# Gathers that pass over the edges of the other block

## The chip, the cores and the metric

The kernel runs on one core of one Trainium2 chip. The metric is the device time of one execution in microseconds (us), the median of the runs shown; lower is better.

## The reference

Four graph layers run one after the other over 6,250 nodes of 256 features and 106,250 edges that are sorted by destination. Each layer is followed by a residual and a layer norm.

```python
x = _layernorm(x + gat(x, W, att_src, att_dst) + bias)              # attention layer
x = _layernorm(x + relu(layernorm(mlp(x + segment_sum(x[src], dst)) + x)))
x = _layernorm(x + gat(relu(gat(x, ...)), ...))                     # two attention layers
x = _layernorm(x + segment_sum((x @ Wr[type])[type, src] * w, dst)) # 16 relations
# gat: h = x @ W;  a = leaky_relu(a_src[src] + a_dst[dst])
#      out = segment_sum(softmax_over_dst(a) * h[src], dst)
```

So five times in an execution a row of a table is needed for each of the 106,250 edges and has to be summed into the row of the edge's destination: three times with attention weights, once plain, once with an edge weight.

## The kernel before

The nodes are cut into 49 blocks of 128, the sorted edges into 831 tiles of 128. A tile whose edges belong to two blocks is visited twice, once for each block, so that a walk over all edges has 831 + 48 = 879 steps, filled up to 885 = 59 batches of K = 15. A step has one tile and one block. `lay_out_walk` works out on the chip which tile and block each step has, gathers the tiles' edges, and leaves for each step a column of 128 numbers in tables that stay in SBUF: the row to gather (`g.rows`, `g.rel_rows`), the place of the destination in the block (`g.place`), the edge weight, and what the attention needs of segment boundaries. A place below 0 or above 127 is an edge of the other block; the comparison against 0 to 127 then gives it an all-zero line in the one-hot matrix, and its gathered row adds nothing.

In an aggregation GpSimd (POOL) starts one indirect DMA for each step: 128 indices, one to a partition, fetch 128 rows from DRAM into one of 15 places of one of three slots (`G`). The functions are `aggregate_attention` (used three times, tags a0, a2, a3; gather at L716, rows of 268 floats) and `aggregate` (twice, tags a1 and a4; gather at L1067, rows of 256 floats). Their `gather` does the same for a batch: wait until the slot is free (`summed`), copy the batch's 15 columns of indices to `idx` (L712, L1063), wait for that copy, issue 15 gathers. Three batches are the body of a hardware loop.

DVE makes the one-hot of each step from `g.place` (L833, L1092, L1096), PE multiplies it with the gathered rows (L788, L1081), DVE adds the product to the block's sums (L852, L1112). In the attention DVE also works out the softmax maxima of the next batch (L879 to L972), ACT takes the exponentials (L816) and scales the rows, 60 instructions a batch (L821). The slot's rows are overwritten by the scaled ones in place. The order on each engine is written out by hand and tied by semaphores.

The layout of the walk stands at the start: DVE does a chain of small instructions, each waiting for the one before (`w.step`), after the edge tiles have come in (L302 to L341); PE and ACT then turn the seven arrays (L257, L270).

Of the kernel before, what the change touches and what calls it, by code (L numbers as in the profile page):

```python
# [17 lines left out]
FP32 = mybir.dt.float32  # L18
# [3 lines left out]
ALU = mybir.AluOpType  # L22
# [4 lines left out]
P = 128  # L27
NODES, EDGES, DIM = 6250, 106250, 256
HEADS, CH = 4, 64
RELS = 16  # L30
BLOCKS = -(-NODES // P)
LAST = NODES - (BLOCKS - 1) * P
PADN = BLOCKS * P
# [3 lines left out]
K = 15  # L37
BATCHES = -(-STEPS // K)
STEPP = BATCHES * K
CHUNKS = -(-STEPP // P)  # L40
CPAD = CHUNKS * P
SLOTS = 3
# [8 lines left out]
NOWHERE = 1 << 20  # L51
# [5 lines left out]
def flat(ap):  # L57

    return ap.rearrange("p a b -> p (a b)")
# [38 lines left out]
def lay_out_walk(nc, sem, g, src, dst, etype, weight):  # L98
# [6 lines left out]
    with Memory(nc) as sb:  # L105
# [13 lines left out]
        sid = sb.sb("w_sid", [P, CHUNKS], FP32)  # L119
# [8 lines left out]
        mrow = sb.sb("w_mrow", [P, CHUNKS, P + 1], FP32)  # L128
        dlb = sb.sb("w_dlb", [P, CHUNKS, P], BF16)
        small = sb.sb("w_small", [P, 3, CHUNKS], FP32)  # L130
        diags = sb.sb("w_diags", [P, 2, P], FP32)
        along = sb.sb("w_along", [P, 2, STEPP], FP32)
        on_first = sb.sb("w_on_first", [P, 1], FP32)
# [10 lines left out]
        with nc.Block() as block:  # L144
# [129 lines left out]
            def _(dve):  # L274
                w = Own(own)
# [30 lines left out]
                rows_a, rel_a, place_a, w_a, foll_a, st_a, end_a = (arr[:, a] for a in range(NARR))  # L306
# [14 lines left out]
                for c in range(CHUNKS):  # L321
                    w.step(dve, dve.tensor_scalar(place_a[:, c, :], dsts[:, c, :], tid_f[:, c:c + 1],
                                                  None, ALU.add))
                w.step(dve, dve.tensor_copy(w_a, roww[:, :, :]))

                w.step(dve, dve.tensor_scalar(dlb[:, :, :], place_a, -1.0, float(P), ALU.max, ALU.min))

# [275 lines left out]
def aggregate_attention(nc, sem, g, tag, first=False):  # L603
# [12 lines left out]
    with Memory(nc) as sb:  # L616
# [49 lines left out]
        def all_batches(eng, turn):  # L666

            with eng.Fori(0, LOOPS) as i:
                for b in range(SLOTS):
                    turn(i * SLOTS + b, i, b)  # L670
            for b in range(PEELED):
                turn(LOOPS * SLOTS + b, LOOPS, b)
# [24 lines left out]
        with nc.Block() as block:  # L697

            @block.gpsimd
            def _(pool):  # L700
                pool.sem_inc(summed, FREE)
                pool.sem_inc(added, OHS)
                pool.sem_inc(t01_ok, 1)
                pool.sem_inc(node_ok, 1)
                pool.sem_inc(diag_ok, 1)
                pool.memset(idx[:, :, :], 0).then_inc(begun, 1)  # L706
                pool.wait_ge(begun, 1)

                def gather(q, i, b):

                    pool.wait_ge(summed, q * K + K)
                    pool.tensor_copy(idx[:, b, :], g.rows[:, bass.ds(q * K, K)]).then_inc(idx_ok, 1)  # L712
                    pool.wait_ge(idx_ok, q + 1)
                    pool.sem_inc(begun, 1)
                    for k in range(K):
                        pool.indirect_dma_start(  # L716
                            out=G[:, b, k, :], out_offset=None, in_=g.table,
                            in_offset=bass.IndirectOffsetOnAxis(ap=idx[:, b, k:k + 1], axis=0))\
                            .then_inc(rows_in[b], 16)

                all_batches(pool, gather)
# [304 lines left out]
def aggregate(nc, sem, g, tag, table, rows, weights):  # L1026

    OHS = RING
    with Memory(nc) as sb:
        G = sb.sb(f"{tag}_rows", [P, SLOTS, K, DIM], FP32)  # L1030
        idx = sb.sb(f"{tag}_idx", [P, SLOTS, K], U32)
        onehot = sb.sb(f"{tag}_onehot", [P, OHS, P], FP32)
        p_sum = sb.ps(f"{tag}_psum", [P, OHS, 512])
        idx_ok, begun = sem(f"{tag}_idx_ok"), sem(f"{tag}_begun")
        rows_in = [sem(f"{tag}_rows_in{b}") for b in range(SLOTS)]
        onehot_ok = sem(f"{tag}_onehot_ok")
        summed = sem(f"{tag}_summed")
        added = sem(f"{tag}_added")
        FREE = SLOTS * K
        AHEAD = OHS - 1  # L1040
        LOOPS = (BATCHES - 1) // SLOTS
        PEELED = BATCHES - LOOPS * SLOTS

        def all_batches(eng, turn):
            with eng.Fori(0, LOOPS) as i:
                for b in range(SLOTS):
                    turn(i * SLOTS + b, i, b)
            for b in range(PEELED):
                turn(LOOPS * SLOTS + b, LOOPS, b)

        with nc.Block() as block:  # L1051

            @block.gpsimd
            def _(pool):
                pool.sem_inc(summed, FREE)
                pool.sem_inc(added, OHS)
                pool.memset(idx[:, :, :], 0).then_inc(begun, 1)  # L1057
                pool.wait_ge(begun, 1)

                def gather(q, i, b):  # L1060

                    pool.wait_ge(summed, q * K + K)
                    pool.tensor_copy(idx[:, b, :], rows[:, bass.ds(q * K, K)]).then_inc(idx_ok, 1)  # L1063
                    pool.wait_ge(idx_ok, q + 1)
                    pool.sem_inc(begun, 1)
                    for k in range(K):
                        pool.indirect_dma_start(  # L1067
                            out=G[:, b, k, :], out_offset=None, in_=table,
                            in_offset=bass.IndirectOffsetOnAxis(ap=idx[:, b, k:k + 1], axis=0))\
                            .then_inc(rows_in[b], 16)  # L1070

                all_batches(pool, gather)

            @block.tensor
            def _(pe):
                def turn(q, i, b):
                    pe.wait_ge(rows_in[b], i * (16 * K) + 16 * K)
                    for k in range(K):
                        pe.wait_ge(onehot_ok, q * K + k + 1)
                        pe.wait_ge(added, q * K + k + 1)  # L1080
                        nc.tensor.matmul(p_sum[:, k % OHS, 0:DIM], onehot[:, k % OHS, :],  # L1081
                                         G[:, b, k, :], start=True, stop=True).then_inc(summed, 1)

                all_batches(pe, turn)

            @block.vector
            def _(dve):
                def make_onehot(q, k):
                    s = q * K + k
                    dve.wait_ge(summed, s + (FREE - OHS + 1))  # L1090
                    if weights is None:
                        dve.tensor_scalar(onehot[:, k % OHS, :], g.iota_f[:, :],  # L1092
                                          g.place[:, bass.ds(s, 1)], None, ALU.is_equal)\
                            .then_inc(onehot_ok, 1)
                    else:
                        dve.tensor_scalar(onehot[:, k % OHS, :], g.iota_f[:, :],  # L1096
                                          g.place[:, bass.ds(s, 1)], weights[:, bass.ds(s, 1)],
                                          ALU.is_equal, ALU.mult).then_inc(onehot_ok, 1)

                def turn(q, i, b, last=False):  # L1100
                    _, blk = nc.values_load_multi_w_load_instructions(
                        g.block_of[0:1, bass.ds(q * K, K)], engines=[ENG.DVE], min_val=0,
                        max_val=BLOCKS - 1, skip_runtime_bounds_check_because=SKIP)
                    for k in range(K):
                        if not last or k + AHEAD < K:
                            make_onehot(q, k + AHEAD)
                        s = q * K + k
                        dve.wait_ge(summed, s + (FREE + 1))

                        dve.wait_ge(added, s + OHS)  # L1110
                        acc = flat(g.sums[:, bass.ds(blk[k], 1), 0:DIM])
                        dve.tensor_tensor(acc, acc, p_sum[:, k % OHS, 0:DIM], ALU.add)\  # L1112
                            .then_inc(added, 1)

                dve.memset(g.sums[:, :, :], 0.0)
                dve.drain()
                dve.wait_ge(added, OHS)
                for k in range(AHEAD):
                    make_onehot(0, k)
                with dve.Fori(0, LOOPS) as i:  # L1120
                    for b in range(SLOTS):
                        turn(i * SLOTS + b, i, b)
                for b in range(PEELED):
                    turn(LOOPS * SLOTS + b, LOOPS, b, last=b == PEELED - 1)
# [573 lines left out]
def graph_layers(nc, a, out, stages=99):  # L1698
    with Memory(nc) as sb, Memory(nc) as attention:
        used = []  # L1700

        def sem(name):
# [3 lines left out]
        g = Kept(nc, sb, attention)  # L1706
        todo = [
            lambda: lay_out_walk(nc, sem, g, a["src"], a["dst"], a["edge_type_16"],
                                 a["edge_weight1"]),
            lambda: load_nodes(nc, sem, g, a["x"]),  # L1710
# [62 lines left out]
```

## Time and profile before

| | us |
|---|---|
| median of 3 runs | 7697.8 |
| lowest and highest run | 7691.99 and 7698.43 |
| span of the profiled execution, first to last instruction | 7682.0 |

The page and the trace are of one profiled execution, whose span is the last line of the table; its own time outside the span is not listed apart from the runs, which lie 10.0 to 16.4 us above it. Of the span the engines are busy: PE 61%, DVE 57%, ACT 40%, POOL 56%. These are averages over stages of very different kinds: the layout (to about 106 us), the first projection, the walk a0 (230 to 1480), its finish, the walk a1 (1668 to 2820), the perceptron, the walks a2 (3099 to 4302) and a3 (4489 to 5695), the relation products (to about 6440), the walk a4 (6441 to 7594), the last norm.

### The profile page before, as it was taken

Reading aid. Unit: us, or ns where it says so; the run is one execution under the profiler, and the core shown is the slowest. Engines: PE = TensorE matmul, PEld = TensorE weight load, DVE = VectorE, ACT = ScalarE, POOL = GpSimd, SP = SyncE. Lnnn points to the kernel's source line nnn. Section 1 sums busy time; section 2 is a strip of 40 time slices with the busy share of each in tenths; the row PEclk is TensorE's granted clock in tenths of the full one; section 3 lists DMA queues with packets and bytes.
Section 4 is the critical chain, followed back from the end, with each engine's and each line's share of the span. In section 5 each row is a group of like instructions: output and inputs, shape, how many; then the busy total and the mean of one; then the engine's idle time right before and its main releaser. Section 6 shows DMA issues by size and latency. Waiting matters only on the chain. (4 is left out here: it accounts for less than half of the span.)

```text
span 7682.0 us, 110208 instructions
## 1 busy us (share of the span) xinstructions
PE 4715.6 (61%) x17128; PEld 3388.6 (44%) x17129; DVE 4411.7 (57%) x15315; ACT 3094.4 (40%) x11987; POOL 4304.1 (56%) x4756
## 2 busy tenths in 40 slices
PE   4566666604444447577777557777769996444442
PEld 2444444403333336344444334444448885333332
DVE  1577777774444447677777657777771112444445
ACT  1566666600000004577777447777753331000000
POOL 0566666427777750677777247777740003777774
PEclk9677767757766768677777677777779998776776
DMA  3444444423333321444444344444445444333333
GB/s 110 148 144 143 144 144 141 120 89 101 101 101 101 101 77 54 130 129 128 127 129 128 104 126 132 126 129 127 130 115 171 166 165 128 101 101 101 101 100 89
DMA packets 448014, 922.12 MB, mean 120 GB/s; under 512 B 84248, under 2 KB 270885, under 8 KB 447621
## 3 DMA queue, kind: packets, MB, share of 16 engines
q0 software_dynamic: 213072, 598.43, 28.1%
q1 hardware_dynamic: 234565, 320.40, 12.6%
q14 instruction: 353, 2.89, 0.1%
q8 instruction: 24, 0.39, 0.0%
HBM read 725.98 MB, written 168.54 MB: 116 GB/s over the span
## 5 line engine op out<-in xcount | busy, mean ns | idle before, releaser
L716 POOL DMA_INDIRECT sb_a_rows<-gat_rows,sb_a_idx x2655 | 2542.2, 958 | 898.9 <-issue 752.2
L821 ACT ACTIVATE sb_a_rows<-sb_a_rows,sb_a_ex 128x65 f32<-128x65 f32 x10620 | 2563.6, 335 | 5.7
L788 PE MATMUL ps_a_psum<-sb_a_rows,sb_a_onehot 128*128 128x268 f32 x5310 | 2107.4, 546 | 422.7 <-DVE sb_a_onehot L833 259.1
L1081 PE MATMUL ps_a_psum<-sb_a_rows,sb_a_onehot 128*128 128x256 f32 x3540 | 1076.5, 473 | 1413.4 <-DMA sb_a_rows<-node_rows,sb_a_idx 781.0
L788 PEld LDWEIGHTS ps_a_psum<-sb_a_rows,sb_a_onehot 128*128 128x128 f32 x5310 | 1276.9, 263 | 1006.2 <-DVE sb_a_onehot L833 616.8
L1081 PEld LDWEIGHTS ps_a_psum<-sb_a_rows,sb_a_onehot 128*128 128x128 f32 x3540 | 827.1, 243 | 1662.8 <-issue 1407.7
L1112 DVE TENSOR_TENSOR sb_sums<-sb_sums,ps_a_psum 128x256 f32 x1770 | 741.4, 419 | 878.7 <-PE ps_a_psum L1081 868.0
L833 DVE TENSOR_SCALAR sb_a_onehot<-sb_iota_f,sb_place 128x128 f32<-128x128 f32 x2655 | 784.7, 296 | 681.2 <-issue 597.7
L852 DVE TENSOR_TENSOR sb_sums<-sb_sums,ps_a_psum 128x268 f32 x2478 | 1067.8, 431 | 68.1 <-PE ps_a_psum L788 25.8
L1067 POOL DMA_INDIRECT sb_a_rows<-relation_rows,sb_a_idx x885 | 841.4, 951 | 299.3 <-issue 237.3
L1067 POOL DMA_INDIRECT sb_a_rows<-node_rows,sb_a_idx x885 | 840.2, 949 | 299.3 <-issue 237.3
L761 PE MATMUL ps_a_pnode<-sb_scores,sb_a_turned 128*128 x2655 | 351.5, 193 | 575.9 <-DVE sb_a_turned L874 287.9
L1247 PE MATMUL ps_rel_py<-sb_rel_w,sb_rel_xt 128*128 128x256 f32 x3136 | 686.5, 380 | 0.0
L1247 PEld LDWEIGHTS ps_rel_py<-sb_rel_w,sb_rel_xt 128*128 128x128 f32 x3136 | 593.5, 190 | 78.9
L761 PEld LDWEIGHTS ps_a_pnode<-sb_scores,sb_a_turned 128*128 128x128 bf16 x2655 | 268.2, 101 | 731.6 <-issue 664.4
L1057 POOL MEMSET sb_a_idx<- 128x45 uint32 x2 | 0.3, 138 | 944.8 <-ACTq L1051 944.8
L1547 ACT ACTIVATE sb_mlp_zt<-ps_mlp_pt 128x256 f32<-128x256 f32 x49 | 18.1, 380 | 1212.5 <-PE ps_mlp_pt L1503 1212.0
L1166 ACT ACTIVATE sb_end_std<-sb_end_std 128x7 f32<-128x7 f32 x7 | 1.5, 208 | 1236.0 <-DVE sb_end_std L1153 1236.0
L816 ACT ACTIVATE sb_a_ex<-sb_a_alpha 128x124 f32<-128x124 f32 x177 | 54.3, 307 | 1092.8 <-DVE sb_a_alpha L962 1092.8
L1096 DVE TENSOR_SCALAR sb_a_onehot<-sb_iota_f,sb_place,sb_edge_w 128x128 f32<-128x128 f32 x885 | 315.7, 357 | 174.6 <-issue 174.6
L1269 ACT ACTIVATE sb_rel_out<-ps_rel_py 128x512 f32<-128x512 f32 x392 | 234.0, 597 | 441.6 <-PE ps_rel_py L1247 441.6
L706 POOL MEMSET sb_a_idx<- 128x45 uint32 x3 | 0.4, 140 | 667.3 <-POOLq L1744 480.9
(198 smaller groups left out, 3789.6 us busy)
## 6 DMA issues: line engine op xcount, KB each, us to landing
relation_rows<-sb_rel_out SPq DMA_DIRECT2D x98, 1024.0 KB, 4.4
sb_a_turned<-edge_to_node SPq DMA_DIRECT2D x118, 480.0 KB
sb_a_rows<-gat_rows,sb_a_idx POOLq DMA_INDIRECT x2655
sb_a_places<-places_in_block SPq DMA_DIRECT2D x59, 480.0 KB
edge_to_node<-sb_a_turned SPq DMA_DIRECT2D x59, 480.0 KB
gat_rows<-sb_p_rows SPq DMA_DIRECT2D x21, 938.0 KB, 4.3
sb_f_own_rows<-gat_rows SPq DMA_DIRECT2D x21, 938.0 KB
sb_a_rows<-node_rows,sb_a_idx POOLq DMA_INDIRECT x885
```

Source lines behind the costliest of these rows:

```text
L716: pool.indirect_dma_start(out=G[:, b, k, :], out_offset=None, in_=g.table, in_offset=bass.IndirectOffsetOnAxis(ap=idx[:, b, k:k + 1], axis ...
L761: last = nc.tensor.matmul(p_node[:, k * 6 * HEADS:(k + 1) * 6 * HEADS], turned01[:, k * P:(k + 1) * P], g.scores[:, bass.ds(blk[k], 1), :, ...
L788: nc.tensor.matmul(p_sum[:, k % OHS, 0:ROW], onehot[:, k % OHS, :], G[:, b, k, :], start=True, stop=True).then_inc(summed, 1)
L821: last = act.activation(part, part, ACT.Copy, scale=ex[:, b, k * HEADS + h:k * HEADS + h + 1])
L833: dve.tensor_scalar(onehot[:, k % OHS, :], g.iota_f[:, :], g.place[:, bass.ds(s, 1)], None, ALU.is_equal)\
L852: dve.tensor_tensor(acc, acc, p_sum[:, k % OHS, 0:ROW], ALU.add)\
L1067: pool.indirect_dma_start(out=G[:, b, k, :], out_offset=None, in_=table, in_offset=bass.IndirectOffsetOnAxis(ap=idx[:, b, k:k + 1], axis=0))\
L1081: nc.tensor.matmul(p_sum[:, k % OHS, 0:DIM], onehot[:, k % OHS, :], G[:, b, k, :], start=True, stop=True).then_inc(summed, 1)
L1096: dve.tensor_scalar(onehot[:, k % OHS, :], g.iota_f[:, :], g.place[:, bass.ds(s, 1)], weights[:, bass.ds(s, 1)], ALU.is_equal, ALU.mult).t ...
L1112: dve.tensor_tensor(acc, acc, p_sum[:, k % OHS, 0:DIM], ALU.add)\
L1247: last = self.nc.tensor.matmul(self.p_y[:, n % self.BANKS, r * DIM:(r + 1) * DIM], self.xT[:, self.BUF[k], f * P:(f + 1) * P], self.w3[:, ...
L1269: act.activation(self.out[:, n * self.PAIR:(n + 1) * self.PAIR, :] .rearrange("p r d -> p (r d)"), self.p_y[:, n % self.BANKS, :], ACT.Copy)\
```

## The change

The layout gets six more DVE instructions. They mark the places that are not in 0 to 127, keep the marks of the steps from 45 (= SLOTS × K) on, multiply them by 1,048,576 and add the result to both index tables, for the edges 1 to 127 of every tile (edge 0 keeps its index). Each of the gathers of the walks gets a bound, the last row of its table, and the flag that an index above the bound is no error: for such an index nothing is to be copied, and the slot keeps what an earlier batch has left there.

```diff
+        away = sb.sb("w_away", [P, CHUNKS, P], FP32)
+        late = sb.sb("w_late", [P, CHUNKS], FP32)
...
                 w.step(dve, dve.tensor_copy(w_a, roww[:, :, :]))
+
+                w.step(dve, dve.tensor_scalar(away[:, :, :], place_a, 0.0, float(P - 1), ALU.max,
+                                              ALU.min))
+                w.step(dve, dve.tensor_tensor(away[:, :, :], place_a, away[:, :, :], ALU.not_equal))
+                w.step(dve, dve.tensor_scalar(late[:, :], sid[:, :], float(SLOTS * K), float(NOWHERE),
+                                              ALU.is_ge, ALU.mult))
+                w.step(dve, dve.tensor_tensor(
+                    away[:, :, :], away[:, :, :],
+                    late[:, :].unsqueeze(2).to_broadcast([P, CHUNKS, P]), ALU.mult))
+                w.step(dve, dve.tensor_tensor(rows_a[:, :, 1:], rows_a[:, :, 1:],
+                                              away[:, :, 1:], ALU.add))
+                w.step(dve, dve.tensor_tensor(rel_a[:, :, 1:], rel_a[:, :, 1:],
+                                              away[:, :, 1:], ALU.add))
...
                         pool.indirect_dma_start(
                             out=G[:, b, k, :], out_offset=None, in_=g.table,
+                            bounds_check=PADN - 1, oob_is_err=False,
...
                         pool.indirect_dma_start(
                             out=G[:, b, k, :], out_offset=None, in_=table,
+                            bounds_check=RELS * PADN - 1, oob_is_err=False,
```

The order of instructions changes at one place. On DVE, in the layout, these rows stood after the arrays have been filled (`sb_x` is the room that holds the seven arrays and the tiles, `sb_w_roww` the gathered weights, `sb_w_dlb` the places in bf16):

```order
L324 COPY sb_x<-sb_w_roww 128x896
L326 TENSOR_SCALAR sb_w_dlb<-sb_x 128x896
L328 TENSOR_TENSOR sb_x<-sb_x 128x896
L329 MEMSET sb_w_mrow 128x7
L330 TENSOR_SCALAR sb_w_mrow<-sb_x 128x7x128
```

In the changed kernel, with its own line numbers:

```order
L326 COPY sb_x<-sb_w_roww 128x896
L328 TENSOR_SCALAR sb_w_away<-sb_x 128x896
L330 TENSOR_TENSOR sb_w_away<-sb_x,sb_w_away 128x896
L331 TENSOR_SCALAR sb_w_late<-sb_w_sid 128x7
L333 TENSOR_TENSOR sb_w_away<-sb_w_away,sb_w_late 128x896
L336 TENSOR_TENSOR sb_x<-sb_x,sb_w_away 128x7x127
L338 TENSOR_TENSOR sb_x<-sb_x,sb_w_away 128x7x127
L341 TENSOR_SCALAR sb_w_dlb<-sb_x 128x896
L343 TENSOR_TENSOR sb_x<-sb_x 128x896
L344 MEMSET sb_w_mrow 128x7
L345 TENSOR_SCALAR sb_w_mrow<-sb_x 128x7x128
```

Six rows are put in ahead of the places' copy; the rest keeps its order. On POOL the rows of a batch of the walk a1 are the same in both kernels but for their line numbers; in the changed kernel they read:

```order
L1079 COPY sb_a_idx<-sb_src_rows 128x15
L1080 REGISTER_ALU
L1083 DMA sb_a_rows<-node_rows,sb_a_idx 128x256 x15
L1078 ISA
L1079 ISA
```

What this view leaves out are register moves. In the built program each of the 375 gathers that carry a bound (25 batch bodies of 15) has one ahead of it on POOL, which puts the bound into a register; the kernel before has none there.

## Rows read from the trace of the kernel before

**Rows 1.** Busy time by engine in the walks a1, a2, a3, a4, a0 (core 0)
```profile
core 0: us, PE busy (x) PEld busy (x) DVE busy (x) ACT busy (x) POOL busy (x), PEclk, DMA share, GB/s
1668.00:2820.00 1152.00, 525.35 (x1740) 409.01 (x1740) 529.41 (x1746) 0.00 (x0) 852.20 (x943) 0.69 0.35 101
3099.00:4302.00 1203.00, 863.11 (x2857) 551.10 (x2857) 872.70 (x3443) 881.42 (x3558) 855.28 (x943) 0.72 0.45 127
4489.00:5695.00 1206.00, 858.62 (x2858) 551.64 (x2859) 878.27 (x3444) 858.21 (x3540) 858.10 (x943) 0.72 0.45 127
6441.00:7594.00 1153.00, 532.44 (x1740) 404.63 (x1740) 558.83 (x1746) 0.00 (x0) 853.28 (x943) 0.70 0.35 100
230.00:1480.00 1250.00, 820.41 (x2803) 537.88 (x2804) 901.35 (x3431) 843.06 (x3477) 863.69 (x940) 0.72 0.50 145
```
**Rows 2.** POOL in order of time around a batch's end in a1
```profile
2016.85 0.95 POOL L1067 DMA_INDIRECT sb_a_rows<-node_rows,sb_a_idx  x1 [0.30 <-issue]
2018.10 0.94 POOL L1067 DMA_INDIRECT sb_a_rows<-node_rows,sb_a_idx  x1 [0.30 <-issue]
2019.04 0.20 POOL L1063 COPY sb_a_idx<-sb_src_rows 128x15 uint32 x1
2020.06 0.97 POOL L1067 DMA_INDIRECT sb_a_rows<-node_rows,sb_a_idx  x1 [0.81 <-POOL sb_a_idx L1063]
```
**Rows 3.** Who waited for whom, longest in total, whole execution
```profile
PE ps_a_psum L1081 <- DMA sb_a_rows<-node_rows,sb_a_idx: 781.0, 59, 171.1
PE ps_a_psum L1081 <- DMA sb_a_rows<-relation_rows,sb_a_idx: 631.8, 59, 28.3
...
POOL sb_a_idx L712 <- PE ps_a_psum L788: 151.4, 88, 4.3
```
**Rows 4.** L1067 and L716, all gathers of the walks
```profile
L1067 POOL DMA_INDIRECT sb_a_rows<-node_rows,sb_a_idx x885: 942/946/1008, 1668.6 to 2818.5; - x177
L1067 POOL DMA_INDIRECT sb_a_rows<-relation_rows,sb_a_idx x885: 942/946/1031, 6441.5 to 7592.5; - x177
...
L716 POOL DMA_INDIRECT sb_a_rows<-gat_rows,sb_a_idx x2655: 942/946/1382, 230.1 to 5677.2; - x190
```
**Rows 5.** L816, one exponential a batch: a0, then a2, then a3
```profile
L816 ACT ACTIVATE sb_a_ex<-sb_a_alpha x57: 306/307/308, 257.2 to 1462.6; 128x124 f32<-128x124 f32 x57
...
L816 ACT ACTIVATE sb_a_ex<-sb_a_alpha x59: 306/307/308, 3126.8 to 4301.9; 128x124 f32<-128x124 f32 x59
...
L816 ACT ACTIVATE sb_a_ex<-sb_a_alpha x59: 306/307/308, 4515.9 to 5694.5; 128x124 f32<-128x124 f32 x59
```
**Rows 6.** DVE in order of time, layout
```profile
48.71 0.17 DVE L320 TENSOR_SCALAR sb_w_tid_f<-sb_w_bcol 128x7 f32<-128x7 f32 x1
48.91 2.22 DVE L322 TENSOR_SCALAR sb_x<-sb_x,sb_w_tid_f 128x128 f32<-128x128 f32 x7
51.17 0.63 DVE L324 COPY sb_x<-sb_w_roww 128x896 f32<-128x896 f32 x1
51.83 0.63 DVE L326 TENSOR_SCALAR sb_w_dlb<-sb_x 128x896 bf16<-128x896 f32 x1
52.49 1.09 DVE L328 TENSOR_TENSOR sb_x<-sb_x 128x896 f32<-128x896 f32 x1
```
**Rows 7.** POOL's sequencer: register instructions (L1045), then L1063 in 2007 to 2008
```profile
L1045 POOLq MOVE  x2: 38/38/38, 1667.3 to 6440.1; - x2
...
L1063 POOLq FUSED_REGOPS  x1: 37/37/37, 2007.2 to 2007.2; - x1
```
**Rows 8.** The layout's gathers: rows of 385 and of 128 words
```profile
L178 POOL DMA_INDIRECT sb_w_rowi<-edge_table,sb_w_tid x7: 946/947/1101, 24.8 to 39.9; - x7
...
L180 POOL DMA_INDIRECT sb_w_roww<-weight_table,sb_w_tid x7: 941/944/947, 26.2 to 41.2; - x7
```
**Rows 9.** POOL's copy of 15 columns of indices
```profile
L1063 POOL COPY sb_a_idx<-sb_src_rows 128x15 uint32 x57 | 11.8, 207 | 0.5 <-POOL sb_a_idx L1057 0.4
```

## The prediction

> **What bounds the kernel now.** I read the stages first (busy time by engine), since the whole span mixes nine of them. In the walks a1 and a4 PE and DVE are busy under half of 1,152 us, ACT not at all, and the DMA engines 35% [rows 1]. POOL shows 852 us, and the order of time says why that is full: each gather takes 0.95 us, the next begins 0.30 us after it "on issue", and at a batch's end a copy of 0.20 and a gap of 0.81 come in [rows 2]. So a batch takes 15 gathers at 1.25 us and some 0.8 more, 19.56 us, and 59 batches 1,154 us: the whole stage. The waits agree: PE waits for rows to land in every one of the 59 batches of either walk [rows 3], and POOL never waits for PE there. **a1 and a4 are bound by POOL's issue of 885 gathers each.**
>
> In the attention walks POOL has the same 885 gathers at the same duration [rows 4], so its own pace is the same 19.56 us a batch. But the exponentials, one a batch, come every (1462.6 − 257.2) / 56 = 21.5 us in a0, 1175.1 / 58 = 20.26 in a2 and 1178.6 / 58 = 20.32 in a3 [rows 5], and POOL waits there for PE to free a slot, 151.4 us over 88 batches [rows 3]. **a0, a2 and a3 are bound by the chain of DVE, PE and ACT**; POOL has 0.7 to 0.8 us to spare a batch in a2 and a3, some 50 ns a gather, and 1.9 us in a0, 130 ns a gather. A gather that gets up to 50 ns longer costs nothing there, and one that gets shorter brings nothing.
>
> **What is skipped.** A walk gathers 885 × 128 = 113,280 rows for 106,250 edges. Of the 7,030 others 308 are edge 0 of a tile or lie ahead of step 45. That leaves 6,722, which stand in 97 of the 885 steps: 5,960 in 91 steps at block borders, 65 on average, and 762 in the six filling steps. That is 5.9%, 7.6 rows a gather on average. All 885 gathers are still issued. The bytes of 5.9% of the rows are saved on DMA engines that are 35 to 50% busy [rows 1], behind a generator that sets the pace: nothing.
>
> **Part 1, the layout.** Six DVE instructions in a chain that PE, ACT and SP wait for. The clamp is like L326, 0.63 us; the comparison, the product and the two sums like L328, 1.09 each; the factor like L320, 0.17; each starts some 0.04 after the one before [rows 6]. 0.63 + 4 × 1.09 + 0.17 + 6 × 0.04 = **+5.4 us**, all of it on the path.
>
> **Part 2, a register move ahead of each gather.** Such a move took 38 ns. POOL's sequencer works ahead: the register instruction that belongs to the copy at 2019.04 ran at 2007.2, nine gathers earlier [rows 2, 7]. So 14 of a batch's 15 moves lie under the running gathers. The first stands behind the wait for the copy, in the gap of 0.81. 118 batches of a1 and a4 × 38 ns = **+4.5 us**; in the attention it lies in the slack. If the cover fails, see the third rival.
>
> **Part 3, what a bounded gather takes.** No row shows one. The comparison adds work for every one of 128 indices, and a skipped row saves some.
> - The comparison: the low end is one more column of indices in a pass that runs anyway. POOL's copy of 15 columns takes 207 ns [rows 9], so 14 ns a column. The high end is one more pass of its own, 207 ns. I am nearer the low end, because no instruction is added: load, compare, select, three columns' worth, 41 ns.
> - The saving: at the low end nothing, as a skipped index must be read and compared too. At the high end all of a gather's 946 ns [rows 4] is per row, 7.4 ns each, 56 ns a gather. I take a third, 2.5 ns a row, 19 ns a gather, because gathers of rows of 385 and of 128 words take 947 and 944 ns [rows 8]: size is no part of it, so much must be fixed.
>
> Net +22 ns a gather. In a1 and a4 1,770 × 22 ns = **+39 us**. In the attention 15 × 22 = 0.33 us a batch, under the slack: 0.
>
> A rule of the Trainium skill weighs against any effect per row: "DMA: Bandwidth & Descriptors", section "Anatomy of one DMA — SWDGE (gpsimd) path", calls descriptor generation a small, variable part of which much can be emitted before it shows. By that rule part 3 would be zero and the sum +10 us, the first rival. The trace has only gathers of 128 rows, so no row of it can decide this.
>
> **Sum:** 5.4 + 4.5 + 39 = +49 us. Against the profiled span 7682.0 → 7731; the median lies 15.8 above that span, so **7747 us**, 0.6% slower. With net 5 to 50 ns a gather the forecast's own range is 7717 to 7796. What a measurement of this kernel can tell from no change is about 0.2%, 15.4 us.
>
> **Rivals.**
> - *Nothing per gather* (chance 0.22). The comparison is hidden and a skipped row costs as much as a gathered one. For: 942 and 946 ns as minimum and median [rows 4] read like a fixed piece of work. Against: an added function that costs nothing in the very loop it stands in. +9.9 us, 7708. That the chip does not skip at all gives the same time.
> - *Skipped rows are saved and the comparison is free* (0.32): **the time falls.** The place is POOL in a1 and a4, since there nothing else is near the bound. 6,722 × 7.4 ns = 50 us a walk at most, 99 in two, 0 in the attention. With +9.9: 7697.8 − 89 = 7608 at most; at half the price 7658. It decides from the point where a skipped row saves more than 17 times what a comparison costs, as there are 16.9 indices to each skipped one. For: 7.4 ns a row is a plausible piece of work for two descriptors built one by one. Against: that ratio.
> - *The moves are not covered* (0.04). Then 1,770 × 38 ns = 67 us in place of 4.5: 7809. Against: the lead of nine gathers [rows 2, 7].
> - *A dear check* (0.09), another way through the generator. At net +100 ns: 177 us in a1 and a4, and in a2 and a3 15 × 0.1 − 0.76 = 0.74 us over the slack × 118 = 87: 7972. At the high end, net +180: 319 + 229 + 44 (a0) + 9.9, near 8300.
>
> **How the numbers follow.** The forecast, a check that costs a little more than the skips return, gets 0.33; it is the likeliest by a hair, as the ratio of 17 speaks for it. Slower by over 0.2%: 0.33 + 0.04 + 0.09 = 0.46. Within 0.2%: 0.22. Faster: 0.32. The range reaches over all of the faster rival, to 7600, and up to 7900, which takes in the uncovered moves and leaves out most of the dear check. It is wide because two signs hold most of the chance.
>
> **What the profile would show.** Right: a median of 955 to 995 ns for L1083 where L1067 had 946, or a gap above 0.30; a1 and a4 some 20 us longer each; a2 and a3 unchanged within 5 us; fewer waits of POOL for PE in them; fewer bytes on POOL's queue by 5.9%. The gap behind the copy goes from 0.81 to 0.85. The faster rival: the same 942 as minimum for full gathers, and 97 shorter ones a walk, by up to half. The first rival: 946 everywhere. What would make me wrong above all is the unit price of a comparison: 1 ns for each of 128 indices is 227 us in a1 and a4.

## The result and the profile after

The changed kernel takes 7807.7 us (median of 4 runs, 7806.5 to 7810.0) against 7694.9 us for the kernel before on the same chip (7685.4 to 7698.4). The ratio is 1.015, with an interval of [1.0135, 1.0164]: 113 us slower. I had forecast slower, by 49 us.

The bytes say that the change does what it claims. In the page of the changed kernel the queue of POOL's gathers moves 563.18 MB where it moved 598.43, with exactly as many packets as before, 213,072:

```profile
DMA packets 448017, 886.89 MB, mean 114 GB/s; under 512 B 92298, under 2 KB 279280, under 8 KB 447621
...
q0 software_dynamic: 213072, 563.18, 26.5%
```

6,722 rows × (3 × 1,072 + 2 × 1,024 bytes) is 35.4 MB; 35.25 are gone. Where the time went stands in the busy time by engine of the walks a1, a2, a3, a4 and a0, the same columns as [rows 1]:

```profile
1672.00:2875.00 1203.00, 532.15 (x1740) 418.01 (x1740) 531.67 (x1746) 0.00 (x0) 899.95 (x943) 0.68 0.32 91
3149.00:4375.00 1226.00, 865.74 (x2871) 553.75 (x2871) 877.03 (x3462) 889.67 (x3593) 905.13 (x943) 0.71 0.43 119
4555.00:5780.00 1225.00, 875.50 (x2871) 558.16 (x2871) 879.20 (x3461) 866.60 (x3575) 904.01 (x943) 0.69 0.43 119
6518.00:7723.00 1205.00, 523.66 (x1740) 393.26 (x1740) 561.43 (x1746) 0.00 (x0) 901.72 (x943) 0.71 0.32 91
237.00:1490.00 1253.00, 827.65 (x2815) 541.67 (x2816) 907.83 (x3454) 846.71 (x3493) 910.28 (x943) 0.71 0.49 139
```

POOL's column grew by 48 us in a1 and a4, those of the other engines hardly at all. The instructions of the gathers of the plain walks (L1083) and of the attention (L731), each with the register move ahead of it on POOL's sequencer, as duration minimum/median/maximum:

```profile
L1083 POOLq MOVE  x1770: 29/29/38, 1671.5 to 7710.3; - x197
L1083 POOL DMA_INDIRECT sb_a_rows<-node_rows,sb_a_idx x885: 995/1002/1055, 1672.3 to 2873.8; - x177
L1083 POOL DMA_INDIRECT sb_a_rows<-relation_rows,sb_a_idx x885: 995/1002/1087, 6518.6 to 7721.9; - x177
...
L731 POOL DMA_INDIRECT sb_a_rows<-gat_rows,sb_a_idx x2655: 995/1002/1495, 237.9 to 5761.0; - x190
```

The minimum went from 942 to 995 and the median from 946 to 1002 [rows 4]. No gather is as short as the shortest before, though 97 a walk have up to 127 of their 128 rows passed over. I sorted the 885 gathers of a1 by the number of rows that each passes over, which follows from the inputs: the mean is 1.003 us for the 788 that pass over none, 1.003 for the others, 1.00 for the eight that pass over 127. **The bound has a fixed price, about 54 ns a gather, and a row passed over returns nothing of it.** From the first gather of a1 to the last is 1201.5 us against 1149.9, in a4 1203.3 against 1151.0: +103.9 us.

The batch's end in a1, POOL in order of time:

```profile
2017.07 1.00 POOL L1083 DMA_INDIRECT sb_a_rows<-node_rows,sb_a_idx  x1 [0.30 <-issue]
2018.07 0.21 POOL L1079 COPY sb_a_idx<-sb_src_rows 128x15 uint32 x1
2019.16 1.03 POOL L1083 DMA_INDIRECT sb_a_rows<-node_rows,sb_a_idx  x1 [0.87 <-POOL sb_a_idx L1079]
2020.49 1.00 POOL L1083 DMA_INDIRECT sb_a_rows<-node_rows,sb_a_idx  x1 [0.30 <-issue]
```

Between gathers the gap is still 0.30, as in [rows 2]: 14 of 15 moves are covered. Behind the copy it is 0.87 instead of 0.81.

The attention walks grew as well. From the first gather of a2 to the first of a3 is 1406.1 us (before 1389.2), from there to a4 1963.3 (before 1952.5): +27.7 us where I had 0. One exponential a batch again, a2 and a3:

```profile
L832 ACT ACTIVATE sb_a_ex<-sb_a_alpha x59: 306/306/308, 3177.0 to 4366.2; 128x124 f32<-128x124 f32 x59
...
L832 ACT ACTIVATE sb_a_ex<-sb_a_alpha x59: 306/306/308, 4583.0 to 5771.2; 128x124 f32<-128x124 f32 x59
```

That is 20.50 and 20.49 us a batch, where it was 20.26 and 20.32 [rows 5]. POOL's own batches in a2 now take 20.4 to 20.7 us, each of them. POOL waits for a slot in all attention walks together 38.6 us instead of the 151.4 of [rows 3], and all of it is in a0; in a2 and a3 it waits for nothing:

```profile
POOL sb_a_idx L727 <- PE ps_a_psum L804: 38.6, 22, 3.8
```

The six instructions of the layout, DVE in order of time:

```profile
50.53 0.63 DVE L326 COPY sb_x<-sb_w_roww 128x896 f32<-128x896 f32 x1
51.19 0.63 DVE L328 TENSOR_SCALAR sb_w_away<-sb_x 128x896 f32<-128x896 f32 x1
51.85 1.09 DVE L330 TENSOR_TENSOR sb_w_away<-sb_x,sb_w_away 128x896 f32<-128x896 f32 x1
52.98 0.17 DVE L331 TENSOR_SCALAR sb_w_late<-sb_w_sid 128x7 f32<-128x7 f32 x1
53.19 1.09 DVE L333 TENSOR_TENSOR sb_w_away<-sb_w_away,sb_w_late 128x896 f32<-128x896 f32 x1
54.31 1.08 DVE L336 TENSOR_TENSOR sb_x<-sb_x,sb_w_away 128x889 f32<-128x889 f32 x1
55.43 1.08 DVE L338 TENSOR_TENSOR sb_x<-sb_x,sb_w_away 128x889 f32<-128x889 f32 x1
56.55 0.63 DVE L341 TENSOR_SCALAR sb_w_dlb<-sb_x 128x896 bf16<-128x896 f32 x1
```

From L328 to L341 are 5.36 us, for 5.4 forecast. The first gather of a0 comes 7.8 us later, at 237.9 us for 230.1.

### The profile page after: what moved, and what is told of

Same layout as the page of the kernel before. It is cut to its first block and busy times, and to the rows that moved or that the text cites. A ratio compares the mean times of both kernels' runs of the same rounds, so it can differ in the third digit from the quotient of the medians.

```text
span 7808.1 us, 114639 instructions
## 1 busy us (share of the span) xinstructions
PE 4727.0 (61%) x17128; PEld 3389.7 (43%) x17129; DVE 4418.0 (57%) x15321; ACT 3094.7 (40%) x11987; POOL 4539.4 (58%) x4756
## 3 DMA queue, kind: packets, MB, share of 16 engines
q0 software_dynamic: 213072, 563.18, 26.5%
## 5 line engine op out<-in xcount | busy, mean ns | idle before, releaser
L731 POOL DMA_INDIRECT sb_a_rows<-gat_rows,sb_a_idx x2655 | 2682.9, 1010 | 910.4 <-issue 746.7
L1083 POOL DMA_INDIRECT sb_a_rows<-relation_rows,sb_a_idx x885 | 889.7, 1005 | 303.3 <-issue 240.0
L1083 POOL DMA_INDIRECT sb_a_rows<-node_rows,sb_a_idx x885 | 888.0, 1003 | 303.1 <-issue 237.9
```

The lines of the kernel that those rows point to most:

```text
L731: pool.indirect_dma_start(out=G[:, b, k, :], out_offset=None, in_=g.table, bounds_check=PADN - 1, oob_is_err=False, in_offset=bass.Indirec ...
L1083: pool.indirect_dma_start(out=G[:, b, k, :], out_offset=None, in_=table, bounds_check=RELS * PADN - 1, oob_is_err=False, in_offset=bass.In ...
```

## The experiments

Times are medians; "before" is the kernel before on the same chip in the same series, 7693.7 us in the first four, 7685.1 in the next four, 7687.4 in the last two.

**The bound alone.** The diff is the kernel before plus

```diff
+                            bounds_check=PADN - 1, oob_is_err=False,      # L716
+                            bounds_check=RELS * PADN - 1, oob_is_err=False,  # L1067
```

> The kernel before with the bound on every gather and no index over the end, so that nothing is skipped and the layout is as before. Theory A (the bound costs each gather a fixed 53 to 56 ns in the descriptor generator, and skipped rows return nothing): gathers of a1 and a4 at a median of 1002 ns, each of these walks 52 us longer than before, the whole 7695 + 104 + a few us = about 7802. Theory B (the check costs more, and the skips of the changed kernel gave a part back, at my 2.5 ns a row 19 ns a gather): gathers near 1021 ns here, about 7835 us.

Measured: 7828.5 us, ratio 1.0178 [1.0161, 1.0195]; gathers 994/998/1057 ns. The walks a1 and a4, first to last gather, 1198.8 and 1201.0 us. With nothing to pass over, a gather is no longer than in the changed kernel, which theory B needed. The whole is even 20 us above the changed kernel, 26 above what theory A gave. The interval overlaps with that of the changed kernel, [1.0135, 1.0164], by a hair. The two profiled spans are only 7.6 us apart; in them the first gather of a0 comes 6.9 us earlier here, and from there to a1 it takes 10.7 us longer. Why the medians are 20 us apart stays open but for a part, under what was not expected.

**Nearly everything passed over.** The changed kernel with

```diff
-                w.step(dve, dve.tensor_tensor(away[:, :, :], place_a, away[:, :, :], ALU.not_equal))
+                w.step(dve, dve.tensor_scalar(away[:, :, :], away[:, :, :], 0.0, None, ALU.is_ge))
```

> The changed kernel, but from step 45 on the edges 1 to 127 of every tile get an index over the end. It leaves out nearly all gathered rows, 106,680 of 113,280 a walk, and works on with what the slots hold. Theory A: a gather is still 1002 ns and the time within 10 us of the changed kernel's 7808, with far fewer bytes on POOL's queue. Theory B (a skipped row saves time): at 2.5 ns a row gathers 317 ns shorter from step 45 on, near 690 ns, and a1 and a4 bound by something else, at least 250 us shorter each than in the changed kernel.

This kernel leaves out nearly all rows that its sums need, so only its time counts. Measured: 7807.9 us, ratio 1.0151 [1.0134, 1.0168]. The gathers of a1, and the busy time by engine in a1 (columns as in [rows 1]: the last two numbers are the DMA engines' share and GB/s):

```profile
L1083 POOL DMA_INDIRECT sb_a_rows<-node_rows,sb_a_idx x885: 994/998/1060, 1668.8 to 2868.0; - x177
...
1669.00:2870.00 1201.00, 524.28 (x1740) 409.01 (x1740) 529.61 (x1746) 0.00 (x0) 897.30 (x943) 0.69 0.04 6
```

The traffic is almost gone, 6 GB/s where the changed kernel moves 91, and walk and total stand still. Theory B is dead. So is any account by bandwidth: these walks go at the pace of 885 gather instructions, whatever they move.

**One register for the bound.** The changed kernel with

```diff
+                bound = pool.to_reg((PADN if tag[1] in "023" else RELS * PADN) - 1)
...
-                            bounds_check=PADN - 1, oob_is_err=False,
+                            bounds_check=bound, oob_is_err=False,
```

and the same in `aggregate`.

> The changed kernel, but the bound is moved into a register once a walk instead of ahead of each gather. Theory A: gathers stay at 1002 ns; only the move behind the wait for the index copy goes, 118 x 29 ns = 3 us, so 7800 to 7808. Theory C (it is the moves that cost, the sequencer feeds a gather only after its move): gathers or gaps shorter by 29 ns or more, at 1,770 gathers at least 51 us less, 7757 or below.

Measured: 7791.1 us, ratio 1.0128 [1.0111, 1.0145]. The gathers stay at 995/1002/1057 ns, so the moves are not the price. But the gap behind the copy is back at 0.81:

```profile
2017.37 0.22 POOL L1083 COPY sb_a_idx<-sb_src_rows 128x15 uint32 x1
2018.40 1.03 POOL L1087 DMA_INDIRECT sb_a_rows<-node_rows,sb_a_idx  x1 [0.81 <-POOL sb_a_idx L1083]
```

a1 and a4 are 4.0 and 4.7 us shorter than in the changed kernel, 68 and 80 ns for each of 59 batches. The exposed move costs more than twice its own 29 ns. a2 and a3 are each 3.5 to 7 us shorter too, measured from first gather to first gather. In all it is 17 us where theory A gave 3, and far from the 51 or more of theory C.

**The layout alone.** The changed kernel without bounds, the factor `float(NOWHERE)` set to 0.0.

> The six DVE instructions of the layout alone, with a factor of 0 so that no index changes, and no bound on the gathers. All theories: 5.4 us on the path of the layout, 7700 us, which a measurement of this kernel can hardly tell from before; the trace shows the first gather of a0 5 to 6 us later.

Measured: 7692.9 us, ratio 1.0000 [0.9991, 1.0010]. First gather of a0 at 236.6 us, for 230.1 before. But a1 begins earlier than before, at 1665.9 us for 1668.6: a0, whose gathers nobody touched, is 9.2 us shorter here (1429.3 for 1438.5, first gather to first gather of a1). This is more than scatter. In the five kernels here whose layout has the six instructions this stretch takes 1429.3 to 1435.0 us, in the seven whose layout has not, 1436.0 to 1445.2. So what the layout adds comes back in a0, and the 4.1 us that a0 gains in the changed kernel are of this kind. Why, no run shows. The total can't tell 5.4 us from nothing: its interval reaches 8 us to either side.

**The bound on the plain walks alone**, on L1067 only.

> The kernel before, the bound only on the gathers of a1 and a4 (L1067), nothing over the end. Theory A (a fixed price of 52 to 56 ns a gather, and some 65 ns more in the gap behind the index copy): each of the two walks 51 us longer, a0, a2 and a3 as before, about 7694 + 103 = 7797 us.

Measured: 7781.0 us, ratio 1.0126 [1.0109, 1.0143], +96 us. Gathers 995/1002/1063; a1 and a4 1201.1 and 1204.6 us; from the first gather of a2 to that of a3 1386.1 us and from there to a4 1952.4, as before. The two walks pay what theory A gave them; the whole is 7 us less than its 103.

**The bound on the attention alone**, on L716 only.

> The kernel before, the bound only on the gathers of the attention walks (L716). My prediction's slack of 50 ns a gather would give 0 to 8 us. Theory A, with the slack now seen as 0.70 to 0.76 us a batch and the price 15 x 0.053 + 0.065 = 0.86 us a batch: POOL becomes the bound of a2 and a3, (0.86 - 0.73) x 118 = 15 us, up to 28 us if every part of POOL's lead at the start is lost too; a0 unchanged within its scatter of 9 us. 7694 + 15 to 28 = 7709 to 7722 us, and no wait of POOL for PE in a2 and a3.

Measured: 7718.5 us, ratio 1.0046 [1.0029, 1.0063], +33 us, with no wait of POOL for PE in a2 and a3. The sections of a2 and a3 are 17.2 and 13.0 us longer than before, a0's 3.0. This is a little more than the top of theory A, and rules out the 0 to 8 us of my prediction's slack. Together with the 96 us of the plain walks it makes 129, of the 135 that the bound on all gathers costs.

**The flag.** The bound alone on every gather with `oob_is_err=True`.

> As the run with the bound alone on every gather, but with the flag that an index over the bound is an error. Theory A1 (the comparison with the bound costs the 53 ns): same as the run with the bound alone, gathers near 1000 ns, 7828 us. Theory A2 (it is the passing over without error that costs, another way through the generator): gathers at 946 ns and 7694 to 7705 us.

Measured: 7859.7 us, ratio 1.0228 [1.0211, 1.0245]. With the error flag a gather takes 1,012 ns:

```profile
L1068 POOL DMA_INDIRECT sb_a_rows<-node_rows,sb_a_idx x885: 1007/1012/1072, 1671.9 to 2883.1; - x177
```

The whole is 32 us above theory A1. No index is over the bound here, so nothing fails: the flag alone costs some 12 ns a gather on top of the bound's 54. A2 is out, as the price comes with the bound in either mode. What inside a gather takes the 54 ns, the comparison or something else that a bound brings, no run shows.

**Indices a batch ahead.** The kernel before, no bounds. This is the idea that the reading of the stages suggests in place of the change: shorten POOL's batch.

```diff
+                def copy_indices(n, j, m):
+                    if not isinstance(j, int) or j:
+                        pool.wait_ge(rows_in[m], j * (16 * K))
+                    pool.tensor_copy(idx[:, m, :], rows[:, bass.ds(n * K, K)]).then_inc(idx_ok, 1)
+
+                copy_indices(0, 0, 0)
+
                 def gather(q, i, b, last=False):
                     pool.wait_ge(summed, q * K + K)
-                    pool.tensor_copy(idx[:, b, :], rows[:, bass.ds(q * K, K)]).then_inc(idx_ok, 1)
                     pool.wait_ge(idx_ok, q + 1)
                     pool.sem_inc(begun, 1)
                     for k in range(K):
+                        if k == K // 2 and not last:
+                            copy_indices(*after(i, b))
```

The same stands in the attention's `gather`. The first three batches are written out, so that no wait has a value of zero. The copy for the next batch now comes half a batch ahead of its first gather.

> The kernel before without bounds, but POOL copies the indices of batch q+1 in the middle of batch q's gathers, so that no gather waits for a fresh copy. Theory A says that a1 and a4 are bound by POOL's own pace and nothing else: the gap of 0.81 us behind the copy should shrink to about 0.30, 0.5 us a batch, 59 x 0.5 = 30 us in each of a1 and a4, and nothing in the attention walks, which the chain of DVE, PE and ACT binds: 7694 - 59 = 7635 us. Against it: if the rows' landing or PE bound these walks, no change.

Measured: 7599.3 us, ratio 0.9891 [0.9874, 0.9907]. POOL around the copy:

```profile
2015.91 0.95 POOL L1094 DMA_INDIRECT sb_a_rows<-node_rows,sb_a_idx  x1 [0.30 <-issue]
2016.85 0.21 POOL L1082 COPY sb_a_idx<-sb_src_rows 128x15 uint32 x1
2017.22 0.97 POOL L1094 DMA_INDIRECT sb_a_rows<-node_rows,sb_a_idx  x1 [0.16 <-POOL sb_a_idx L1082]
```

Copy and gap now take 0.37 us together, hardly more than the 0.30 that stands between two gathers anyway. The batch is 18.88 us instead of 19.52, from first gather to first gather, and a1 and a4 are 37.5 us shorter each, 1112.4 and 1113.5. The attention sections are 3 and 6 us shorter, where I expected nothing. In all it is 86 us where I had 59: the gap went to 0.16, not to 0.30.

**The change on top of that.** The changed kernel with the same edit.

> The changed kernel (six layout instructions, indices over the end, bound on every gather) with the indices copied one batch ahead. Theory A (a fixed price of about 55 ns a gather, paid only where POOL sets the pace): against the index-ahead kernel without bounds, 7599 us, +5.4 for the layout, +1770 x 0.055 = 97 in a1 and a4; in a2 and a3 POOL's batch is now 15 x 1.305 + 0.2 = 19.8 us, under the 20.3 of the others, so the 24 to 28 us that the attention paid go away: 7599 + 103 = 7702 us. If the attention pays its share whatever POOL's pace is: 7730.

Measured: 7696.1 us, ratio 1.001 [1.000, 1.0019] to before, 96.7 us above the index-ahead kernel without the change, which ran in another series (the medians of before are 2.3 us apart). The gathers of the two plain walks:

```profile
L1110 POOL DMA_INDIRECT sb_a_rows<-node_rows,sb_a_idx x885: 994/998/1076, 1666.1 to 2824.5; - x177
L1110 POOL DMA_INDIRECT sb_a_rows<-relation_rows,sb_a_idx x885: 994/998/1111, 6445.3 to 7604.6; - x177
```

1158.4 and 1159.3 us, +46 each against the kernel with indices ahead. The sections of a2 and a3 are 1389.6 and 1955.8 us, as in the kernel before, with bounded gathers, and 3.6 and 9.2 above the index-ahead kernel. POOL waits for a slot again in a2 and a3, 26.9 and 33.6 us, where the index-ahead kernel waits 71.4 and 71.7. So most of what the attention paid goes away once POOL's batch is shorter than that of the others; 12.8 us stay, and of these no run shows the cause.

**Without the filling steps.** The index-ahead kernel, whose last batch of each walk issues 9 gathers for its 9 real steps, with the waits for its rows shortened to match.

```diff
+FILL = STEPP - STEPS
...
-                    for k in range(K):
+                    for k in range(K - FILL if last else K):
...
+                    filling = FILL if isinstance(q, int) and q == BATCHES - 1 else 0
-                    pe.wait_ge(rows_in[b], i * (16 * K) + 16 * K)
+                    pe.wait_ge(rows_in[b], i * (16 * K) + 16 * (K - filling))
```

> The index-ahead kernel without bounds, and without the gathers of the six filling steps (nothing real is left out: those steps add zeros). Theory A (POOL's time goes by the number of gathers, not of rows): six gathers of 1.25 us fewer at the end of a1 and of a4, 7.5 us each, nothing in the attention: 7599 - 15 = 7584 us. They hold 762 of the 6,722 rows that the change passes over. If the number of gathers did not matter: 7599.

DVE's wait in the attention is shortened in the same way. Measured: 7581.0 us, ratio 0.9862 [0.9845, 0.9878]. a1 and a4, first to last gather, 1105.5 and 1107.3 us, 6.9 and 6.2 shorter. Leaving out six gathers of 885 in each walk returns 18 us in all; passing over a seventeenth of all rows returned next to nothing. It is the fastest kernel here, 106 us under the kernel before and 227 under the changed one, by the medians of the series.

## Why the prediction was right in sign and wrong in size

**What bounds the kernel**: right, and shown. The kernel that moves 6 GB/s in a1 takes as long as the one that moves 91, and shortening POOL's batch by 0.64 us shortened a1 and a4 by 37.5 us each, 59 times that.

**Part 1**: right in size, 5.36 us for 5.4. That all of it is on the path is not borne out: the kernel with the layout alone reached a1 no later than the kernel before.

**Part 2**: the cover holds, 14 of 15 moves cost nothing; that the 15th costs 38 ns was too little, it is 60 to 80. Taking it away returned 8.7 us in a1 and a4, for the 4.5 forecast.

**Part 3** is the first step that failed, in both of its terms. The bound, which I priced as a comparison, costs 54 ns, not 41, and the third of the per-row share that I gave back for skips, 19 ns, is zero. The reason that I gave against a per-row saving was in my hands: row size did not matter, and minimum and median stood 4 ns apart. I still took a third, as a middle between two ends. With 54 ns instead of 22: 1,770 × 54 = 96 us for 39. The rule of the Trainium skill that I weighed, "DMA: Bandwidth & Descriptors", section "Anatomy of one DMA — SWDGE (gpsimd) path", that much can be emitted before descriptor generation shows, would have made the whole part zero. For the share per row the measurement came out so: 127 rows passed over did not shorten a gather of 1,002 ns (998 in the run that passes nearly everything over). That fewer descriptors were built is not shown, as the packets stayed the same. For the bound it did not come out so: its 54 ns were paid in full.

**The slack of the attention** is the second. I read 0.7 to 0.8 us a batch off the pace of the exponentials, or 50 ns a gather, and put the price there at nothing. What POOL had to spare stands in its waits for a slot. In the kernel before, a2 and then a3:

```profile
  PE ps_a_psum L788: 31.1, 21
...
  PE ps_a_psum L788: 31.9, 23
```

That is 63.0 us in 118 batches, 0.53 a batch. With 22 ns a gather it would still have held. At 15 × 54 + 65 = 875 ns a batch it did not: 118 × 0.875 = 103 us against 63 us of waits leaves 40, and from first gather to last a2 and a3 grew by 22.3 and 17.6 us. POOL waits for nothing there any more and became the bound of both. Not all of the 40 us reach the stages: the last exponential of such a walk came 17.4 us after POOL's last gather in a2, and comes 10.2 after it now. 27.7 us were paid in the changed kernel, and 30.2 in these two stages (33 in all) in the run with the bound on the attention alone. The formula of my last rival, price minus slack, gives (0.875 − 0.76) × 118 = 14 us with the slack that I had read.

A first gather of a0 that comes 7.8 us later, plain walks 103.9 and attention 27.7 make 139.4. Against it stand 4.1 us in a0, and 9.2 between the last gathers of a1 and a4 and what follows them, 7.4 of which are explained in the last section. The 126.1 us that are left are the difference of the two profiled spans. The medians lie 113 apart. In the changed kernel each run is 1.8 us above its span, and in the kernel before, where the record lists both, about 2.2; so the 15.8 us that I put around the span of before were mostly that its profiled execution lay some 10 us below the median.

The sign is no great merit: I gave "slower" a chance of 0.46. And the rival of the uncovered moves, at 7809 us, comes within 2 us of the measured time by coincidence, as the run with one register shows that the moves are covered.

## What to carry to other kernels

Where a stage is the pace of gather instructions, count instructions, not rows or bytes: a bound costs each of them about 6% and an index passed over gives nothing back. Look at what stands between the gathers, too: a copy that the next instruction must wait for cost 0.71 us a batch (0.20 and the gap of 0.81, less the usual 0.30) where the same copy made half a batch ahead cost 0.07. And a resource with 3 to 4% to spare is a bound in waiting: read its slack from its waits, and price a change for the case that the slack is gone, not only up to it.

## What was not expected

Passing rows over does return something, at the end of a walk and not in the gather instructions. The six filling steps gather row 0 of the table 128 times each. Here is the last gather of a4 and the PE instruction that its landing releases, first in the kernel before:

```profile
7592.51 0.95 POOL L1067 DMA_INDIRECT sb_a_rows<-relation_rows,sb_a_idx  x1 [0.30 <-issue]
7598.42 4.80 PE L1081 MATMUL ps_a_psum<-sb_a_rows,sb_a_onehot 128*128 128x256 f32 x14 [12.96 <-DMA sb_a_rows<-relation_rows,sb_a_idx]
```

and in the changed kernel:

```profile
7721.89 1.00 POOL L1083 DMA_INDIRECT sb_a_rows<-relation_rows,sb_a_idx  x1 [0.30 <-issue]
7724.22 7.99 PE L1098 MATMUL ps_a_psum<-sb_a_rows,sb_a_onehot 128*128 128x256 f32 x23 [10.52 <-DMA sb_a_rows<-relation_rows,sb_a_idx]
```

5.91 us from the start of the gather to PE before, 2.33 after; in a1 6.00 and 2.18. An ordinary batch of the kernel before has 3.0 (from 2018.10 to 2021.1 us). With the bound and nothing passed over it is 5.74 in a4, and in the run without filling steps 3.63 in a1 and 3.85 in a4. So the last batch lands 2 to 3 us later when its filling gathers, which read one row 128 times, are in it, and passing them over returned 3.6 and 3.8 us. That reading one row makes them slow is the likely reason, but no run tells it from others. It is a small part of what separates the bound alone from the changed kernel.

The error flag on a bounded gather costs another 12 ns though no index fails it, and a register move that stands behind a wait costs 60 to 80 ns, not its own 29. The time that the layout adds comes back in a0, and no run says why.
